# Attention scores as full-array products with zero-filled query halves

### What does this kernel compute?

```python
latent = einsum('btc,rc->btr', hidden, basis_w)            # rank 64
head_mats = 0.5*(core + core.T)/16 + (head_residual - mean over heads)
lt  = einsum('btr,hrs->bhts', latent, head_mats)           # queries, 64 wide
att = softmax(causal(einsum('bhts,bus->bhtu', lt, latent) / 8))
y   = (att @ v) @ o_w.T + o_b                              # T 2048, C 1024
x   = layernorm(x + y)
h   = gelu(x @ binarized(w1).T + b1)                       # 4096 wide
x   = layernorm(x + h @ binarized(w2).T + b2)
```

### Which lines change?

The query tile of a pair becomes two tiles of 128 partitions, one for each head, each with the other head's half zero. The zeros are written once, at the start. The scores of each head become one product over 128 partitions; the doubled latent is its weights. ScalarE writes the two query halves in two instructions. `sq64` moves into `Praw`, with one more wait, to make room.

```diff
-    sq64 = sb("sq64", [64, TC], BF16)
-    qp = [sb(f"qp{i}", [128, TC], BF16) for i in range(2)]
+    qz = [[sb(f"qz{i}{h}", [128, TC], BF16) for h in range(2)] for i in range(2)]
+    sq64 = Praw[0:64, :]
...
                 elif it.kind == "S":
                     c0, j = first_col(it), it.j
                     w.wait_ge(sem["act_q"], PAIRS * c + it.p + 1)
-                    e.matmul(bank[:, c0:TC], latd[0:64, 128 * j:128 * j + 128], qp[it.p % 2][0:64, c0:TC],
-                             start=True, stop=True, tile_position=(0, 0))
-                    e.matmul(bank[:, TC + c0:2 * TC], latd[64:128, 128 * j:128 * j + 128], qp[it.p % 2][64:128, c0:TC],
-                             start=True, stop=True, tile_position=(64, 0)).then_inc(sem["pe_s"], 1)
+                    w.wait_ge(sem["dve_const"], 1)
+                    for h in range(2):
+                        mm = e.matmul(bank[:, TC * h + c0:TC * h + TC], latd[:, 128 * j:128 * j + 128],
+                                      qz[it.p % 2][h][:, c0:TC], start=True, stop=True)
+                    mm.then_inc(sem["pe_s"], 1)
...
                 w.wait_ge(sem["pe_n2"], c)
-                e.activation(sq64[:], pO[0:64, 0:TC], AF.Square).then_inc(sem["act_latsq"], 1)
+                w.wait_ge(sem["dve_ot"], PAIRS * c)
+                e.activation(sq64, pO[0:64, 0:TC], AF.Square).then_inc(sem["act_latsq"], 1)
...
                 if it.kind == "Q":
                     w.wait_ge(sem["pe_q"], it.rank + 1)
-                    e.activation(qp[it.p % 2][:], bank[:, 0:TC], AF.Copy).then_inc(sem["act_q"], 1)
+                    e.activation(qz[it.p % 2][0][0:64, :], bank[0:64, 0:TC], AF.Copy)
+                    e.activation(qz[it.p % 2][1][64:128, :], bank[64:128, 0:TC], AF.Copy).then_inc(sem["act_q"], 1)
...
             e.memset(consts[:, 1:2], -1.0)
+            for i in range(2):
+                e.memset(qz[i][0][64:128, :], 0.0)
+                e.memset(qz[i][1][0:64, :], 0.0)
             e.memset(halfr[:], 0.5).then_inc(sem["dve_const"], 1)
```

More of the change, by code:

```diff
@@ L335, in tensor_program @@
                 w.wait_ge(sem["act_latsq"], c + 1)
-                e.matmul(pO[0:1, 512:512 + TC], ones64[:], sq64[:], start=True,
+                e.matmul(pO[0:1, 512:512 + TC], ones64[:], sq64, start=True,
                          stop=True).then_inc(sem["pe_n2"], 1)
```

### Where does the old version spend its time?

How to read it: one execution, slowest core, us unless ns; L and a number is a source line. 1 busy time by engine, 2 the same in 40 slices (tenths; PEclk the granted TensorE clock), 3 DMA queues, 4 the chain that set the end, 5 groups by cost and what they waited for, 6 DMA issues and landing times.

```text
span 2206.5 us, 25327 instructions; the slowest of 8 cores (2192.3 to 2206.5 us)
## 1 busy us (share of the span) xinstructions
PE 1807.0 (82%) x8310; PEld 706.6 (32%) x8310; DVE 957.3 (43%) x1372; ACT 1081.5 (49%) x1225; POOL 236.1 (11%) x274
## 2 busy tenths in 40 slices
PE   2423576898999989999897789888989898988797
PEld 0101232333433343333342234333433343333343
DVE  1577557466016540344505760466035630444502
ACT  0543068552467635777253215552567545777230
POOL 1000120012100130000110011002101030000300
PEclk9555698899999999999998899999999999999899
DMA  9744047001200012010030103001301011000010
GB/s 191 168 115 148 0 107 256 12 27 39 67 29 31 27 37 78 1 39 20 20 95 20 38 20 86 29 20 39 77 20 39 20 48 48 20 20 20 31 46 38
DMA packets 49854, 120.83 MB, mean 55 GB/s; under 512 B 6336, under 2 KB 22720, under 8 KB 49728
## 3 DMA queue, kind: packets, MB, share of 16 engines
q1 hardware_dynamic: 37248, 106.37, 15.0%
q0 software_dynamic: 12480, 12.85, 4.1%
HBM read 110.94 MB, written 20.97 MB: 60 GB/s over the span
## 4 chain that ended last, share of the span: by engine, by line
PE 65%; DVE 13%; ACT 8%; issue 7%; DMA 5%; POOL 1%; DVEq 0%; ACTq 0%; SPq 0%; POOLq 0%
PE pF L436 19%; PE pSW L424 8%; PE pSX L424 8%; PE pO L389 7%; DVE lrec L679 5%; ACT Pp L511 5%; PE pO L391 4%; PE pO L345 4%; PE pSW L370 4%; PE pSX L370 3%; PE pSW L401 3%; PE pSX L401 2%; DMA vwTs<-vwT 2%; DMA Vt<-w2t 2%; DVE Vt L592 1%
## 5 line engine op out<-in xcount | busy, mean ns | idle before, releaser
L436 PE MATMUL pF<-sw2s,hbuf 128*128 128x512 fp8e4 x2048 | 520.8, 393 | 4.7 <-DVE tmp L711 4.5
L511 ACT ACTIVATE Pp<-pSW,negmc 128x1024 bf16<-128x1024 f32 (+3 forms) x352 | 355.5, 1010 | 205.5 <-PE pO L391 126.1
L657 DVE TENSOR_TENSOR Pp<-Pp,tri 128x256 bf16<-128x256 bf16 x256 | 77.2, 307 | 737.3 <-ACT Pp L511 736.4
L511 ACT ACTIVATE Pp<-pSX,negmc 128x1024 bf16<-128x1024 f32 (+3 forms) x288 | 273.8, 951 | 192.7 <-PE pSX L372 108.3
L389 PE MATMUL pO<-Pp,Vt 128*65 128x512 bf16 (+3 forms) x640 | 245.2, 383 | 111.5 <-DVE Pp L657 109.3
L436 PEld LDWEIGHTS pF<-sw2s,hbuf 128*128 128x128 bf16 x2048 | 204.0, 101 | 239.2 <-issue 39.6
L424 PE MATMUL pSW<-OTf,sw1b 128*128 128x512 bf16 x1024 | 241.1, 390 | 17.7 <-DMA sw1b<-sw1scr 12.0
L391 PE MATMUL pO<-Pp,Vt 128*65 128x512 bf16 (+3 forms) x640 | 233.7, 365 | 0.0
L424 PE MATMUL pSX<-OTf,sw1b 128*128 128x512 bf16 x1024 | 231.5, 379 | 0.0
L679 DVE RECIPROCAL lrec<-lrec 128x512 f32<-128x512 f32 x64 | 214.6, 3353 | 11.8 <-DVE lrec L663 11.8
L728 POOL TENSOR_TENSOR st<-st,consts 128x1 f32<-128x1 f32 x64 | 44.3, 693 | 1394.1 <-DVE st L604 1394.1
(11 more groups left out here) (123 smaller groups left out, 1822.2 us busy)
## 6 DMA issues: line engine op xcount, KB each, us to landing
sw1b<-sw1scr SPq DMA_DIRECT2D x64, 512.0 KB, 3.3
x<-hs SPq DMA_DIRECT2D x32, 512.0 KB, 3.5
Vt<-w1t SPq DMA_DIRECT2D x32, 512.0 KB, 5.4
Vt<-w2t SPq DMA_DIRECT2D x32, 512.0 KB, 5.1
out<-x SPq DMA_DIRECT2D x32, 512.0 KB, 2.6
xT<-hsT POOLq DMA_DIRECT2D x8, 1024.0 KB, 11.7
sw1scr<-sw1b SPq DMA_DIRECT2D x32, 128.0 KB, 4.8
vwTs<-vwT POOLq DMA_DIRECT2D x1, 2048.0 KB, 41.0
```

The source lines that it names most:

```text
L436: mm = e.matmul(pF[:, 512 * half:512 * half + 512], hbuf[:, hc, 128 * tt:128 * tt + 128], sw2s[:, hc, 512 * half:512 * half + 512], start= ...
L511: e.activation(halves(P[:])[:, :, c0:TC], halves(bank[:])[:, :, c0:TC], AF.Exp, bias=negmc[:, 0:1]).then_inc(sem["act_exp"], 1)
L657: e.tensor_tensor(P[:, :, c0:c0 + 128], P[:, :, c0:c0 + 128], tri[:].unsqueeze(1).to_broadcast([128, 2, 128]), op=ALU.mult).then_inc(sem[" ...
```

### How fast was the old version?

| | |
|---|---|
| median of 3 runs | 2290.02 us (2203.62 to 2347.0) |
| the profiled execution, its own time | 2208.03 us |
| its span on the slowest core | 2206.5 us (cores 2192.3 to 2206.5) |
| mean granted TensorE clock, all cores | 0.913 to 0.917 |
| TensorE (PE) products busy | 1807.0 us, 82% |
| ScalarE (ACT) busy | 1081.5 us, 49% |
| VectorE (DVE) busy | 957.3 us, 43% |
| GpSimd (POOL) busy | 236.1 us, 11% |
| chain that ended last, by engine | PE 65%, DVE 13%, ACT 8%, issue 7%, DMA 5% |

### Did it help?

The changed kernel takes 2215.3 us (median of 5 runs, 2214.12 to 2459.84) where the kernel before takes 2204.06 us (2201.96 to 2347.0, 5 runs). The change made the kernel slower by half a per cent. The forecast was 2198 us, so the time lies within the range, on the wrong side of the kernel before.

The account below looks back on a forecast made before the run. The prediction took TensorE in attention (82% busy over the span) as the bound, with weight preparation setting the pace in the first chunk. From 2206 us, 15 less and 7 more gave 2198 us, range 2165 to 2245.

Parts of the forecast that it names:

- 15 us less by the products: Score products in attention: of 30 us net less on TensorE, about half reaches the end, as some steps wait anyway.
- 7 more by the copies: Query copies on ScalarE and the second head's scores coming 0.2 us later: 5 to 10 us for both, entered as 7.
- ScalarE is 49% busy, so little is exposed: Query copies in two halves add 0.6 us for each of 64 pairs, 38 us on ScalarE, little of it exposed.
- The gaps around a pair of half-array products: Score steps on TensorE: the array drains and loads weights in the open at each shape change, 0.10 + 0.10 + 0.03 us.
- 640 x 0.23 = 147 us less: All 640 score steps on TensorE: full-array products pay none of the 0.23 us of gaps, 147 us less.
- 117 us for products that no longer run at the same time: Score products on TensorE run one after the other: 544 full widths x 0.215 us add 117 us.
- 30 us net: TensorE's score steps: 147 us of saved gaps against 117 us of longer products, 30 us less.
- The gain lies nearly all in the diagonal steps: Score steps on diagonal blocks: nearly all of TensorE's 30 us net saving was to come there.
- The strongest way to the other side: Score-step gaps belong to neighbours and stay, 117 us come through almost whole: about 2300 us; slower by over 2% had 0.15.

### Why was the prediction wrong?

The main cause of the slowdown is the second query copy on ScalarE. The two copies with the old half-array products took 2220.24 and 2223.37 us, 0.7 to 0.8% more than the kernel before, and 17.7 us more in attention. The full-array products with a single copy took 1.0013 times the kernel before (0.9985 to 1.0042), and 1.5 us more in attention. In chunks 2, 3, 6 and 7, the long ones with 12 or 16 key blocks, the copies add 15.1 us on their own, the products 5.5, both together 20.8: there the two costs simply add.

The forecast was added up from two terms: 15 us less by the products and 7 more by the copies. Measured by themselves the products gave nothing (1.5 us more in attention) and the copies cost 17.7. Both together cost 11.7 us in attention and not 19, because chunks 4 and 5 then took 7.2 us less than the two effects added up.

Point by point:

- "ScalarE is 49% busy, so little is exposed": 5 to 10 us for the copies and the later second score together. This step failed. It took ScalarE's 49% of busy time over the span for slack at the place. The copies' total, 38 us, was right (1119.4 against 1081.5 us busy). But they made attention 17.7 us longer. In three pairs of each long chunk, ScalarE has the final normalization of a finished block (1.23 us) in the same gap between two exponentials as the query copy, and no idle time to the next exponential; from the last exponential ahead of that gap to the next pair's first it took 4.84 us with the second copy and 4.11 without. These twelve pairs make up 8.4 of the 15.1 us in the long chunks; with the normalization moved four feed-forward units later, the copy cost 0.6 us in them. Another 7.1 us lie at the start of the four chunks, where TensorE waits for the first queries with nothing to hide the copy (1.44 us instead of 0.84 on one core) and the clock was lower for the next products. Part of these 7.1 us is the clock alone: the kernel before with only the normalization moved had the same low clock there (0.77 instead of 0.89 in the first 15 us of chunks 2 and 6) and took 3.7 us more at these four starts without any second copy. In all other pairs of the long chunks idle time of up to 0.94 us took the copy up, and the time from pair to pair stayed at 17.95 or 23.15 us.
- The gaps around a pair of half-array products belong to the change of shape and go away with it: right. A feed-forward product followed by a score step of 384 columns and the values took 1.22 us before and 1.19 after, with no gap left. The Trainium skill says the same in TensorEngine Tiling (Array Packing), Key Properties: changing the tiling mode, not just the tile, drains TensorE. The trace agrees, with about 0.10 us on either side of the pair and 0.03 us more before the second product of the values.
- "640 x 0.23 = 147 us less": every score step was to save its gaps, against 117 us for products that no longer run at the same time, which was to leave 30 us net and 15 at the end. This step failed too. A gap is saved in full only where a score step stands alone and TensorE is not waiting anyway. 112 times two score steps follow each other, around the step for the queries and the one for the sums, and they shared one set of gaps. Here is TensorE in the kernel before, then in the changed one, at the same pair of steps:

```profile
1869.20 0.37 PE L370 MATMUL pSW<-qp,latd 64*128 64x512 bf16 x1 [0.47 <-ACT Pp L511]
...
1869.52 0.41 PE L389 MATMUL pO<-Pp,Vt 128*65 128x512 bf16 x1
...
1869.97 1.03 PE L436 MATMUL pF<-sw2s,hbuf 128*128 128x512 fp8e4 x4
1870.93 0.39 PE L370 MATMUL pSX<-qp,latd 64*128 64x512 bf16 x1
...
1871.16 0.38 PE L370 MATMUL pSW<-qp,latd 64*128 64x512 bf16 x1
...
1871.47 0.41 PE L389 MATMUL pO<-Pp,Vt 128*65 128x512 bf16 x1
```

```profile
1881.43 0.59 PE L372 MATMUL pSW<-qz,latd 128*128 128x512 bf16 x2 [0.47 <-ACT Pp L514]
1881.86 0.38 PE L390 MATMUL pO<-Pp,Vt 128*65 128x512 bf16 x1
...
1882.29 1.03 PE L437 MATMUL pF<-sw2s,hbuf 128*128 128x512 fp8e4 x4
1883.16 0.59 PE L372 MATMUL pSX<-qz,latd 128*128 128x512 bf16 x2
1883.59 0.59 PE L372 MATMUL pSW<-qz,latd 128*128 128x512 bf16 x2
1884.02 0.38 PE L390 MATMUL pO<-Pp,Vt 128*65 128x512 bf16 x1
```

  From the feed-forward products to the values it is 1.50 us before and 1.73 after. And a step that had waited for an exponential (the first row of each) took 0.32 us to the values before and 0.43 after, for its leading gap had been hidden in the wait. By my estimate from these rows, 112 neighbouring steps x 0.23 and the 105 steps that waited for an exponential before x 0.11 take 26 + 12 = 38 us off the 147, and what is left, 109, no longer covers the added 117. Measured, the full-array products with a single copy changed attention by +1.5 us in all: +5.5 in the long chunks, -2.8 in chunks 4 and 5, -1.2 in chunks 0 and 1.
- The gain lies nearly all in the diagonal steps: the side was right, the size was not. With both copies in place, full-array products on the diagonal took the four long chunks from 712.4 to 710.6 us, and those off the diagonal took them to 718.1. Off the diagonal the forecast had them slightly cheaper (0.23 us saved against 0.215 added in each step).
- The strongest way to the other side was that the gaps stay and the added 117 us come through, about 2300 us. It did not happen: the gaps went.
- Nothing was said of the clock. Chunks 4 and 5 took 10.2 us less at a higher clock (0.85 to 0.92 and 0.92 to 0.95). Had they kept their time, the change would have cost about 22 us in attention, by my estimate from the 11.7 and the 10.2. That the change still came out only half a per cent slower, and within the range, is partly luck.

### What carries over to other kernels?

An engine that is half idle over the span can be full at the one place where work is added: before adding an instruction, read the engine's own timeline between the two instructions that it will stand between, in several rounds of the loop, since every second round may hold something else. Count a saved gap only for steps that stand alone and don't wait; neighbours of the same shape shared it, and a wait had already hidden it. For a step of 512 columns that stood alone the gaps here weighed just what the concurrency did: from its start over the values and four feed-forward products to the next step it took 1.74 us with two half-array products and 1.73 us with two full-array ones.

### What did the runs show of the hardware that was not expected?

The attention of chunk 4 ran at a granted clock of 0.842 to 0.855 on all cores before and at 0.914 to 0.915 after the change. The two levels are 2.4 and 1.2 GHz, so TensorE spent about 30% of the stage at 1.2 GHz before and 17% after. Here is one core's chunk 4, before and then changed (window, us, busy time of TensorE's products and weight loads, VectorE, ScalarE and GpSimd, each with its count, then clock, DMA share, GB/s):

```profile
1143.20:1273.80 130.60, 97.01 (x416) 37.02 (x416) 83.17 (x102) 34.74 (x44) 9.87 (x12) 0.85 0.09 28
```

```profile
1159.40:1283.30 123.90, 91.64 (x417) 39.10 (x418) 78.90 (x102) 39.41 (x52) 9.88 (x12) 0.92 0.09 30
```

In seven of the eight pairs TensorE waits there for a mask; in the rows read, VectorE did it only after a reciprocal of 3.35 us. The same core's waits in this stage, before and then changed (us, times, longest):

```profile
PE pO L389 <- DVE Pp L657: 24.1, 7, 4.0
```

```profile
PE pO L390 <- DVE Pp L663: 22.2, 7, 3.5
```

The waits are 0.3 us shorter each, and the clock fell 6 times in the stage instead of 8. That the shorter wait is the reason was not shown. The kernel with full-array products and one copy had the same waits (22.2 us, 7 times) and 0.88 on most cores; the one with full-array products on the diagonal alone and two copies had these waits too, and 0.91 and 123.6 us. What decides it, beyond the length of the wait, stays open.

A copy of 64 partitions took ScalarE as long as one of 128 (0.59 us against 0.60 for 512 columns), so splitting one by partitions doubled it.
